# First stage of a fused attention kernel: x normalised channel-major on ScalarE and turned on TensorE, weights scaled on ScalarE, first value loads moved into the stage

## The chip, the cores and the metric

The kernel runs on the 8 cores of one Trainium2 chip, four cores per image of a batch of two. Each core computes the attention part for its whole image and, in the last part, its own quarter of the image's tokens. The cores don't wait for each other. The metric is the device time in microseconds (us) of the slowest core. Before the change it is 273.84 us, the median of 3 runs (273.23 to 274.53).

## What is computed

The reference works on x of shape (2, 128, 64, 64): 128 channels (C) and 4096 tokens an image. Cut to what the change touches:

```python
x = _gn(x)                        # group norm: 32 groups of 4 channels, over all tokens
x = x.transpose(0, 2, 3, 1)
r = x                             # the residual is the normalised x
y = _ln(x, g1, be1)               # per token, over the 128 channels
y = _na2d(y, qkv_w, qkv_b, rpb, proj_w, proj_b)   # 7 x 7 neighbourhood attention, 4 heads
y = _ln(y, g2, be2)
y = y @ w1.T + bl1
x = y + r
```

After it come two more normalised linear layers with a residual, a linear attention over the tokens and a mixture of 8 experts with two chosen. The change touches none of these.

## The kernel before

The kernel is a row of blocks. In a block each of the five engines (TensorE, VectorE, ScalarE, GpSimd and the sync queue SP, which only issues DMAs) has its own list of instructions, kept in step by semaphores. At the end of a block all five wait for each other. The first block is the stage of this change (lines 380 to 830). The second does the attention, then follow the linear layers and the last part.

An image is cut into 8 bands (NBLK) of 512 tokens (BLK), each of 4 tiles (T) of 128 tokens. X is the image with the channels on the partitions, in four loads (in_x). xT is the same image with the tokens on the partitions, turned by the host and loaded a second time (in_xt).

The first stage does this:

- VectorE takes the statistics of X (L631), and a short chain over TensorE (L780), VectorE and GpSimd (L529) gives gn_scale and gn_bias, a scale and a bias per channel. TensorE turns them into rows that are spread over all partitions (`wide_rows`).
- GpSimd multiplies a band of xT by the scale (`scaled`, L544) and VectorE adds the bias (`normalised`, L705). The result is rT, the normalised x with tokens on the partitions, which is also the residual.
- VectorE takes the per-token statistics from rT (`stats`, L714 to L722), GpSimd the power -0.5 (L554). Of the normalised tiles yn of a band VectorE makes two (L733) and ScalarE two (L592).
- TensorE turns yn to channels (`turn_y`, L814), ScalarE stores it into Y (L598). TensorE then makes the keys (L347) and the values (L358), which ScalarE stores into KEY (L352) and vtok (L363).
- The weights are scaled by the gains g1, g2 and g4 on VectorE (`gain`, L626) and by g3 on ScalarE (L609); a set of small products on TensorE (L785 to L804) makes bias columns and rows from them (`prep_columns`, `prep_rest`).

The values have to be laid out by neighbourhood, with keys on the partitions. They go through a DRAM tensor: SP writes nine groups in this stage (`values_out`, L369, the tensor `values`), and in the second stage loads them into V, 72 loads of 56 KB each (`load_values`, L311). Write i waits until write i - 4 has landed (VBUFS = 4). A load of a strip 0 first waits for the landing of every write that it reads from:

```python
if s == 0:
    for slot in range(VBUFS):
        groups = (last_group(ch) - slot) // VBUFS + 1
        wait(eng, v_out[slot], 16 * groups)
```

For the first load (rows 0 to 7) last_group is 1, for the second (rows 8 to 15) it is 2.

Before the value writes SP has other work, in this order: the image, the constants (keep), the weights (prep_in), half of xT, a fill of the bias table in DRAM with a large number (far, L466), the other half of xT, twelve writes of columns into the table (L477) and eight reads of the table into `tab` (L482). SP issues in the order of its list: what waits there holds all that stands behind it.

Of the kernel before, what the change touches and what calls it, by code (L numbers as in the profile page):

```python
# [10 lines left out]
ALU = mybir.AluOpType  # L11
# [9 lines left out]
P = 128  # L21
# [5 lines left out]
NK = KR * KC  # L27
# [41 lines left out]
def build(nc, x, xt, kept, prep, rows, rpb, laT, expw, rw, rb, expb, own, out):  # L69
    ctx = ExitStack()  # L70
    with ctx:
# [21 lines left out]
        WIDE = ("scale", "bias", "b1", "b3")  # L93
# [283 lines left out]
        with ExitStack() as mem:  # L377
# [37 lines left out]
            tnb = sb(mem, "tnb", [P, 2, T])  # L415
# [3 lines left out]
            PREP = [ps(mem, f"PREP{i}") for i in range(2)]  # L419
            VP = [ps(mem, f"VP{i}") for i in range(2)]  # L420
            TB = [ps(mem, f"TB{i}") for i in range(2)]
            KP = [ps(mem, f"KP{i}") for i in range(2)]

            wq_be, wk_be, wv_be, w1_be, w3_be, wp_bv, w2_be = (PREP[0][:, a:a + 1] for a in range(7))
            gsum = KP[0][:, 0:2]
            w1c_ps, w3c_ps, wpz_ps = (PREP[1][:, k * P:(k + 1) * P] for k in range(3))
            row_ps = PREP[0][0:1, P:3 * P].rearrange("p (k c) -> p k c", k=2)
            tdram = nc.dram_tensor("bias_table", [QR, 3, QC, 3, HEADS, NK], F32, kind="Internal").ap()
            PICKED = [bank[0:COLS, 0:KC // 2 * (RPBN + 1)].rearrange("p (k n) -> p k n", k=KC // 2) for bank in (VP[0], TB[0])]
# [5 lines left out]
            RPB_TURNED = KP[1][0:SPAN, 0:RPBN]  # L435
# [10 lines left out]
            wide_set, wide_turned, wide_ready, xs_ready = (  # L446
                sem(n) for n in ("wide_set", "wide_turned", "wide_ready", "xs_ready"))
            xt_in = [sem(f"xt_in{c}") for c in range(XTPARTS)]
            y_stats, y_mv, y_ve, y_rstd, y_front_ready, y_turned, y_stored = (
                sem(n) for n in ("y_stats", "y_mv", "y_ve", "y_rstd", "y_front_ready", "y_turned", "y_stored"))  # L450
            y_nb, y_back_ready, rest_done = (sem(n) for n in ("y_nb", "y_back_ready", "rest_done"))
# [3 lines left out]
            def _(sp):  # L455
# [6 lines left out]
                for c in range(XTPARTS):  # L462
                    if c == 2:
                        for n in range(3):
                            part = slice(n * 3 * NK, (n + 1) * 3 * NK)
                            sp.dma_start(tdram.rearrange("a c b r h k -> (a c b r h k)").rearrange("(p n) -> p n", p=P)[:, part],  # L466
                                         far[:]).then_inc(table_steps, 16)
                    part = slice(c * NBLK // XTPARTS, (c + 1) * NBLK // XTPARTS)
                    sp.dma_start(xT[:, part, :], xt[:, part, :]).then_inc(xt_in[c], 16)

# [9 lines left out]
                for s in range(STRIPS):  # L480
                    cc = 0 if s == 0 else 2 if s == STRIPS - 1 else 1
                    sp.dma_start(tab[s % HALF * NQ:(s % HALF + 1) * NQ, s // HALF].rearrange("p r h k -> p (r h k)"),  # L482
                                 tdram[:, cc].rearrange("a b r h k -> a b (r h k)")).then_inc(table_steps, 16)

                for i in range(groups_of(NBLK - 1)[0]):
                    values_out(sp, i, vtok[:, i])

            @block.gpsimd
            def _(pool):
# [48 lines left out]
                def scaled(m):  # L538

                    if m < NBLK:  # L540
                        if m == 0:
                            pool.wait_ge(wide_ready, 1)
                        pool.wait_ge(xt_in[m * XTPARTS // NBLK], 16)
                        nc.gpsimd.tensor_tensor(tiled(rT[:, m, :]), tiled(xT[:, m, :]), wide_row("scale"),  # L544
                                                ALU.mult).then_inc(xs_ready, 1)

                scaled(0)
                scaled(1)
# [7 lines left out]
                pool.wait_ge(wide_ready, 3)  # L556

            @block.scalar
            def _(act):
# [27 lines left out]
                def half_apply(m):  # L587
                    if 0 <= m < NBLK:
                        wait(act, y_nb, m + 1)
                        wait(act, y_turned, m - 1)  # L590
                        for t in range(HT, T):
                            nc.scalar.activation(yn[:, m % 2, tile(t)], rT[:, m, tile(t)], ACT.Identity,  # L592
                                                 bias=tnb[:, m % 2, t:t + 1], scale=trs[:, m % 2, t:t + 1]).then_inc(y_back_ready, 1)

                def store_y(m):
                    if 0 <= m < NBLK:
                        wait(act, y_turned, m + 1)
                        nc.scalar.activation(Y[:, m * BROWS + PADT:(m + 1) * BROWS + PADT, R:R + W],  # L598
                                             TB[m % 2][:].rearrange("p (r c) -> p r c", c=W), ACT.Copy).then_inc(y_stored, 1)

                for n, part in enumerate((slice(0, 1), slice(1, 2), slice(2, len(WIDE)))):
                    act.wait_ge(wide_turned, n + 1)
                    nc.scalar.activation(wide_rows[:, part, :].rearrange("p k n -> p (k n)"),
                                         (KP, TB, VP)[n][1][:, part.start * P:part.stop * P],
# [1259 lines left out]
```

## Time and profile before

| | us |
|---|---|
| median of 3 runs | 273.84 |
| the profiled execution, its own time | 274.83 |
| its span, slowest core (7) | 273.0 |
| spans of the 8 cores | 269.4 to 273.0 |
| TensorE busy | 228.5 (84%) |
| VectorE busy | 192.8 (71%) |
| ScalarE busy | 174.7 (64%) |
| GpSimd busy | 152.8 (56%) |

Times in the trace count from the start of the core's span. PE is TensorE (PEld its weight loads), DVE VectorE, ACT ScalarE, POOL GpSimd, SP the sync queue; a q behind a name is the engine's sequencer, which issues DMAs and waits. A row of the order of time gives start, duration, engine, line, operation, what is written and read, and how many such instructions are merged in it. Instructions of an engine overlap a little, so what one takes is best read from its start to the next one's start. The first stage runs from the start to 56.5 us. A matmul of 32-bit numbers is two records.

### The profile page before, as it was taken

The numbers are of one execution on the slowest core, as the hardware profiler recorded it, in microseconds if no ns is written. First come the engines' busy times: TensorE is split into PE (matmuls) and PEld (weight loads), VectorE is DVE, ScalarE is ACT, GpSimd is POOL, SyncE is SP. The second block draws the span as 40 slices with busy tenths as digits, with TensorE's granted clock in tenths as the row PEclk, the third lists the DMA queues.
The fourth block names the chain that finished last, engine by engine and source line by source line (L and its number), as shares of the span: only waits on it lengthen the run. The fifth ranks groups of instructions, "written<-read, shape, count | busy, mean of one in ns | idle before, by whom it ended". The sixth has DMA issues, their size and how long they took to land. (4 is left out here: it accounts for less than half of the span.)

```text
span 273.0 us, 9118 instructions; the slowest of 8 cores (269.4 to 273.0 us)
## 1 busy us (share of the span) xinstructions
PE 228.5 (84%) x3186; PEld 168.7 (62%) x3186; DVE 192.8 (71%) x1010; ACT 174.7 (64%) x523; POOL 152.8 (56%) x208
## 2 busy tenths in 40 slices
PE   0266598978999999899998888949998887999994
PEld 0264385726686868586867675829887764854341
DVE  0779988245677878878888675885878734766984
ACT  1021288949997978778799945846886555253643
POOL 4264794039667888878797862584544530021453
PEclk9999999999999999999999999997999997999988
DMA  6994135442333322410000000000000000000002
GB/s 141 286 326 140 45 129 174 134 123 74 107 104 87 86 81 76 151 31 4 2 6 4 4 2 0 2 1 1 2 0 4 0 0 0 2 1 0 1 0 78
DMA packets 18867, 16.44 MB, mean 60 GB/s; under 512 B 2869, under 2 KB 17158, under 8 KB 18822
## 3 DMA queue, kind: packets, MB, share of 16 engines
q1 hardware_dynamic: 18688, 15.86, 19.9%
q8 instruction: 25, 0.41, 0.6%
q14 instruction: 20, 0.16, 0.2%
q10 hardware_dynamic: 134, 0.02, 0.1%
HBM read 11.66 MB, written 4.20 MB: 58 GB/s over the span
## 5 line engine op out<-in xcount | busy, mean ns | idle before, releaser
L1020 ACT ACTIVATE E<-S,smin 128x140 f32<-128x140 f32 x128 | 51.1, 404 | 4.4 <-DVE smin L956 3.7
L912 POOL TENSOR_TENSOR FR<-E,erec 128x280 f32<-128x280 f32 x64 | 41.5, 654 | 17.6 <-DVE erec L965 17.1
L169 POOL TENSOR_TENSOR rs<-ve,halfneg 128x4 f32<-128x4 f32 x32 | 33.0, 1030 | 29.9 <-DVE ve L161 29.7
L1087 PE MATMUL PP<-keep,FR 128*112 128x128 f32 (+2 forms) x256 | 36.2, 278 | 3.9 <-DVE PT L945 2.2
L956 DVE CUSTOM_DVE_ANT_0 S<-SP,tab 128x140 f32<-128x140 f32 x128 | 33.0, 295 | 8.1 <-PE SP L1073 7.6
L945 ACT ACTIVATE PT<-PP 112x512 f32<-112x512 f32 x48 | 28.3, 590 | 14.8 <-PE PP L1087 14.8
L1087 PEld LDWEIGHTS PP<-keep,FR 128*112 128x112 f32 (+2 forms) x256 | 26.7, 127 | 12.8 <-issue 6.8
L1073 PE MATMUL SP<-KEY,Q 32*32 32x140 f32 x1024 | 23.4, 288 | 2.5 <-PEq L377 1.2
L1020 ACT ACTIVATION_READ_ACCUMULATOR E<-S,smin 128x1 f32 x128 | 24.5, 192 | 0.0
L1073 PEld LDWEIGHTS SP<-KEY,Q 32*32 32x32 f32 x1024 | 14.0, 103 | 13.1 <-issue 10.8
L965 DVE RECIPROCAL erec<-esum 128x2 f32<-128x2 f32 x64 | 10.2, 160 | 13.0 <-ACT E L1020 12.3
L1102 PE MATMUL OP<-PT,V 112*32 112x64 f32 x1024 | 17.6, 220 | 1.3 <-issue 1.3
L1102 PEld LDWEIGHTS OP<-PT,V 112*32 112x32 f32 x1024 | 15.1, 110 | 4.2 <-issue 4.0
L554 POOL TENSOR_TENSOR trs<-tve,halfneg 128x4 f32<-128x4 f32 x8 | 8.4, 1048 | 10.8 <-DVE tve L722 10.8
L1471 POOL TENSOR_TENSOR half<-prod 128x256 f32<-128x256 f32 x8 | 5.8, 730 | 15.0 <-ACT prod L1509 15.0
L1465 POOL TENSOR_TENSOR rs<-ve,halfneg 128x4 f32<-128x4 f32 x2 | 2.0, 1008 | 21.1 <-DVE ve L1585 21.1
L237 ACT ACTIVATE att<-rT,nb,rs 128x128 f32<-128x128 f32 x32 | 13.7, 484 | 0.0
L358 PEld LDWEIGHTS VP<-WV,Y 128*112 128x112 f32 x72 | 9.7, 191 | 4.1 <-issue 4.0
L158 DVE BATCH_NORM_AGGREGATE mvs<-bn 128x2 f32<-128x6 f32 x128 | 11.8, 153 | 0.2 <-issue 0.2
L279 DVE SCALAR_TENSOR_TENSOR xT<-Z,rs,xT 128x128 f32<-128x128 f32 x28 | 7.9, 344 | 5.2 <-PE Z L184 3.4
L631 DVE BATCH_NORM_STATS2 stat<-att 128x6 f32<-128x512 f32 x8 | 5.1, 685 | 8.7 <-DMA att<-in_x 8.7
L945 DVE COPY PT<-PP 112x512 f32<-112x512 f32 x16 | 10.9, 684 | 0.4 <-PE PP L1087 0.4
(321 smaller groups left out, 602.6 us busy)
## 6 DMA issues: line engine op xcount, KB each, us to landing
V<-values SPq DMA_DIRECT2D x72, 56.0 KB
att<-in_x SPq DMA_DIRECT2D x4, 512.0 KB, 8.9
xT<-in_xt SPq DMA_DIRECT2D x4, 512.0 KB, 13.3
values<-vtok SPq DMA_DIRECT2D x9, 224.0 KB, 3.0
tab<-bias_table SPq DMA_DIRECT2D x8, 210.0 KB
bias_table<-far SPq DMA_DIRECT2D x3, 210.0 KB
EW<-in_expw SPq DMA_DIRECT2D x1, 512.0 KB
out<-oT SPq DMA_DIRECT2D x4, 128.0 KB, 1.8
```

The costliest lines, as they stand in the source:

```text
L158: inc(nc.vector.bn_aggr(mvs[k][:, d, t, :], bn[k][:, d, t, :]), f"mv{k}")
L169: inc(nc.gpsimd.tensor_tensor(rs[k][:, m, :], ve[k][:, m % 2, :], halfneg[:], ALU.pow), f"rs{k}")
L237: inc(nc.scalar.activation(xn[:, m % 2, tile(t)], rT[:, m, tile(t)], ACT.Identity, bias=nb[3][:, m, t:t + 1], scale=rs[3][:, m, t:t + 1]), ...
L358: ins = nc.tensor.matmul(bank[0:CHK, tile(n)], Yflat[:, j * CHK:(j + 1) * CHK], WV[:], start=True, stop=True)
L912: nc.gpsimd.tensor_tensor(frames[:, g % DEEP], E[:, g % DEEP], erec[:, g % DEEP, :].unsqueeze(2).broadcast_to([P, 2, NK]), ALU.mult).then_ ...
L945: ins = nc.scalar.activation(dst, src, ACT.Copy) if on_act(g) else nc.vector.tensor_copy(dst, src)
L956: nc.vector.tensor_tensor_reduce(S[:, g % DEEP, t, :], SP[h][:, t * NK:(t + 1) * NK], tab[:, g // HEADS % 2, row_class(m, t), h, :], 1.0, ...
L965: nc.vector.reciprocal(erec[:, g % DEEP, :], esum[:, g % DEEP, :]).then_inc(rec_done, 1)
L1020: nc.scalar.activation(E[:, g % DEEP, t, :], S[:, g % DEEP, t, :], ACT.Exp, bias=smin[:, g % DEEP, t:t + 1], scale=-1.0, accum_out=esum[:, ...
L1073: ins = mm(SP[h][j * NQ:(j + 1) * NQ, t * NK:(t + 1) * NK], Q[hs, m % 2, 2 * s + t, :], KEY[hs, r0:r0 + KR, s * QC:s * QC + KC], start=Tru ...
L1087: ins = nc.tensor.transpose(PP[g % 2][0:keys_in, at:at + P], FR[:, g % DEEP, begin:begin + keys_in], ident)
L1102: ins = mm(OP[hs, 2 * NQ * s:2 * NQ * (s + 1)], V[:, m + c, s, hs], PT[:, (HEADS * n + h) % PTS, c, :, j * NQ:(j + 1) * NQ], start=c == 0, ...
```

## The change

It changes the first stage only, and the first 12 value loads.

- The normalised x is now made with channels on the partitions: ScalarE applies gn_scale and gn_bias to a band of X in one instruction (`affine`), TensorE turns the band into one of three banks TR (`turn_r`), and VectorE takes the per-token statistics from the bank. VectorE alone makes the four normalised tiles of a band, from the bank.
- GpSimd's scaling of xT stays, since rT is the residual, but it is made later, after the power for band m + 2, and nothing in this stage reads it. rT no longer holds gn_bias: the bias is added to b1, which is added to rT in the second stage.
- The weights are scaled on ScalarE (`scale_weight`), between the first affines.
- TensorE's list is written in another order: keys follow in the same round, values of band k - 1 ahead of keys of band k, and PREP, TB and KP have one bank each instead of two.
- On SP the fill with far goes ahead of all of xT, value write 0 stands between the fourth and the fifth read of the table, and the first 12 value loads stand in this stage, two ahead of each of the value writes 3 to 8. The second stage begins with load 12.

The core of the diff:

```diff
@@ sync queue @@
                 sp.wait_ge(pool_set, 1)
-                for c in range(XTPARTS):
-                    if c == 2:
-                        for n in range(3):
...
+                for n in range(3):
+                    part = slice(n * 3 * NK, (n + 1) * 3 * NK)
+                    sp.dma_start(tdram.rearrange("a c b r h k -> (a c b r h k)").rearrange("(p n) -> p n", p=P)[:, part],
+                                 far[:]).then_inc(table_steps, 16)
...
+                for c in range(XTPARTS):
+                    tokens_in(c)
...
                 sp.wait_ge(table_steps, TABLE_OUT)
-                for s in range(STRIPS):
...
-                for i in range(groups_of(NBLK - 1)[0]):
+                for s in range(HALF):
+                    table_in(s)
+                values_out(sp, 0, vtok[:, 0])
+                for s in range(HALF, STRIPS):
+                    table_in(s)
+                values_out(sp, 1, vtok[:, 1])
+                values_out(sp, 2, vtok[:, 2])
+                for i in range(3, groups_of(NBLK - 1)[0]):
+                    for n in range(2 * (i - 3), 2 * (i - 2)):
+                        load_values(sp, *value_loads[n])
                     values_out(sp, i, vtok[:, i])
@@ GpSimd @@
                 for m in range(NBLK):
                     wait(pool, y_ve, m + 1)
-                    wait(pool, y_front_ready, HT * (m - 1))
-                    wait(pool, y_back_ready, HT * (m - 1))
+                    wait(pool, y_ready, T * (m - 1))
                     nc.gpsimd.tensor_tensor(trs[:, m % 2, :], tve[:, m % 2, :], halfneg[:], ALU.pow).then_inc(y_rstd, 1)
-                    scaled(m + 2)
+                    if m >= 2:
+                        scaled(m - 2)
+                scaled(NBLK - 2)
+                scaled(NBLK - 1)
@@ ScalarE @@
-                def half_apply(m):
...
+                def affine(m):
+                    if m < NBLK:
+                        nc.scalar.activation(X[:, m * BLK:(m + 1) * BLK], X[:, m * BLK:(m + 1) * BLK], ACT.Identity,
+                                             bias=gn_bias[:], scale=gn_scale[:]).then_inc(r_made, 1)
+                def scale_weight(dst, src, g):
+                    nc.scalar.activation(dst, src, ACT.Copy, scale=vec[:, VI[g]:VI[g] + 1]).then_inc(w_scaled, 1)
...
                 for k in range(NBLK):
                     store_y(k)
+                    affine(k + AHEAD)
+                    if k == 0:
                         act.wait_ge(cols_done, 6)
+                        widened(2, slice(1, len(WIDE)), VP[1])
+                    if k:
+                        for i in groups_of(k - 1):
                             store_v(act, VP[i % 2], i, vtok[:, i])
+                    if k < NBLK - 1:
+                        store_k(act, KP, k)
@@ VectorE @@
-                def normalised(m):
...
                         for t in range(T):
-                            nc.vector.bn_stats(tstat[:, d, t, :], rT[:, m, tile(t)]).then_inc(y_stats, 1)
+                            nc.vector.bn_stats(tstat[:, d, t, :], TR[m % 3][:, tile(t)]).then_inc(y_stats, 1)
...
-                        for t in range(HT):
-                            nc.vector.tensor_scalar(yn[:, d, tile(t)], rT[:, m, tile(t)],
+                    for t in range(T):
+                        nc.vector.tensor_scalar(yn[:, d, tile(t)], TR[m % 3][:, tile(t)],
@@ TensorE @@
+                def turn_r(m):
+                    if m < NBLK:
+                        pe.wait_ge(r_made, m + 1)
+                        wait(pe, y_ready, T * (m - 2))
+                        for t in range(T):
+                            ins = nc.tensor.transpose(TR[m % 3][:, tile(t)], X[:, m * BLK + t * P:m * BLK + (t + 1) * P], ident)
+                        ins.then_inc(r_turned, 1)
@@ second stage, sync queue @@
                 for n, (ch, s) in enumerate(value_loads):
+                    if n < 2 * (LATE_GROUPS[0] - 3):
+                        continue
```

Two places show the order. On SP, from the column writes to the end of the stage (columns, tab: the bias table; vtok: value groups; V: their loads), before:

```order
L477 DMA bias_table<-columns 24x4x98 x12
L482 DMA tab<-bias_table 32x1x1680 x8
L369 DMA values<-vtok 112x4x128 x9
L377 UNCONDITIONAL_BRANCH
L874 UNCONDITIONAL_BRANCH
L311 DMA V<-values 112x1x128 x20
```

Here no load of V stands ahead of the stage's end, the branch of L377. The same place of SP's list after the change:

```order
L488 DMA bias_table<-columns 24x4x98 x12
L479 DMA tab<-bias_table 32x1x1680 x4
L369 DMA values<-vtok 112x4x128
L479 DMA tab<-bias_table 32x1x1680 x4
L369 DMA values<-vtok 112x4x128 x2
L311 DMA V<-values 112x1x128 x2
L369 DMA values<-vtok 112x4x128
L311 DMA V<-values 112x1x128 x2
L369 DMA values<-vtok 112x4x128
```

The first two loads of V now stand behind value writes 1 and 2 and ahead of write 3; four more pairs and writes follow in the same way up to the branch.

On TensorE, from the first turn of a normalised band on (TB: bank of the turned yn, KP: keys, VP: values), before:

```order
L814 MATMUL TB<-keep,yn 128x128 x8
L347 MATMUL KP<-Y,WK 128x512
L358 MATMUL VP<-WV,Y 112x128 x4
L814 MATMUL TB<-keep,yn 128x128 x4
L347 MATMUL KP<-Y,WK 128x512
L358 MATMUL VP<-WV,Y 112x128 x8
```

All small products of the weights stand ahead of these rows there. After the change (TR: turned x, PREP: small products):

```order
L825 MATMUL TB<-keep,yn 128x128 x4
L777 MATMUL TR<-keep,att 128x128 x4
L806 MATMUL PREP<-w1g,keep 128x128
L807 MATMUL PREP<-w3g,keep 128x128
L808 MATMUL PREP<-bvc,keep 128x1
L770 MATMUL VP<-keep,wide_in 128x128 x2
L347 MATMUL KP<-Y,WK 128x512
L825 MATMUL TB<-keep,yn 128x128 x4
L777 MATMUL TR<-keep,att 128x128 x4
L358 MATMUL VP<-WV,Y 112x128 x4
L347 MATMUL KP<-Y,WK 128x512
```

The small products moved in behind the first turn, a group of turns of x stands in each of the rounds 0 to 4, and the keys of a band follow its turn in the next round at the latest.

## Rows read from the trace of the kernel before

**Rows 1.** The cores: span and mean granted TensorE clock.

```profile
core 7: 273.0 us, clock 0.976
```

**Rows 2.** Waits of SP, 36 to 57 us: total, times, longest.

```profile
SPq L66 <- DMA values<-vtok: 6.3, 3, 5.7
SPq L377 <- PEq L377: 0.2, 1, 0.2
```

**Rows 3.** Order of time, 55 to 56.5 us: start, duration, instruction.

```profile
55.25 0.58 ACT L363 ACTIVATE vtok<-VP 112x512 f32<-112x512 f32 x1
...
55.86 0.30 SPq L369 DMA_DIRECT2D values<-vtok  x1
```

**Rows 4.** The same of TensorE, 52 to 60 us.

```profile
52.15 0.63 PE L814 MATMUL TB<-keep,yn 128*128 128x128 f32 x4
52.61 1.04 PE L347 MATMUL KP<-Y,WK 128*128 128x512 f32 x2
53.49 1.03 PE L358 MATMUL VP<-WV,Y 128*112 128x128 f32 x8
54.36 1.03 PE L190 MATMUL TB<-keep 128*128 128x512 f32 x2
56.58 1.26 PE L1073 MATMUL SP<-KEY,Q 32*32 32x140 f32 x64 [1.19 <-PEq L377]
...
59.64 0.72 PE L1073 MATMUL SP<-KEY,Q 32*32 32x140 f32 x32 [0.62 <-DVE smin L956]
```

**Rows 5.** The same of VectorE and GpSimd, 17 to 32 us.

```profile
17.21 3.87 DVE L626 TENSOR_SCALAR w1g<-prep_in,keep 128x128 f32<-128x128 f32 x1
...
18.52 2.47 POOL L544 TENSOR_TENSOR rT<-xT,wide_rows 128x512 f32<-128x512 f32 x2
...
29.33 0.67 DVE L705 TENSOR_TENSOR rT<-rT,wide_rows 128x512 f32<-128x512 f32 x1
30.04 0.87 DVE L714 BATCH_NORM_STATS2 tstat<-rT 128x6 f32<-128x128 f32 x4
...
31.30 0.15 DVE L729 SCALAR_TENSOR_TENSOR tnb<-tmv,trs 128x4 f32<-128x4 f32 x1
31.38 0.60 DVE L733 TENSOR_SCALAR yn<-rT,tmv,trs 128x128 f32<-128x128 f32 x2
31.89 0.68 DVE L705 TENSOR_TENSOR rT<-rT,wide_rows 128x512 f32<-128x512 f32 x1
```

**Rows 6.** The same of SP, 20 to 65 us.

```profile
20.78 5.83 SPq L477 DMA_DIRECT2D bias_table<-columns  x12
29.28 5.25 SPq L482 DMA_DIRECT2D tab<-bias_table  x8
...
56.61 8.40 SPq L311 DMA_DIRECT2D V<-values  x12
```

**Rows 7.** A stretch: engines' busy time, PEclk, DMA share, GB/s.

```profile
31.30:38.00 6.70, 5.48 (x20) 4.20 (x21) 6.46 (x32) 4.21 (x9) 5.97 (x5) 1.00 0.24 100
```

**Rows 8.** Value writes, 37 to 44 and 49 to 56.5 us.

```profile
L369 SPq DMA_DIRECT2D values<-vtok x4: 317/370/2583, 37.7 to 43.7; - x4
...
DMA to landing us min/median/max: 8.2/10.2/12.1
...
L369 SPq DMA_DIRECT2D values<-vtok x5: 305/305/352, 49.8 to 55.9; - x5
...
DMA to landing us min/median/max: 2.6/2.9/3.0
```

**Rows 9.** Waits of SP over the whole span.

```profile
SPq L482 <- DMA bias_table<-columns: 2.7, 1, 2.7
SPq L477 <- DMA bias_table<-far: 2.1, 1, 2.1
```

**Rows 10.** Order of time of core 4's TensorE, 27 to 33 us.

```profile
27.88 0.60 PE L814 MATMUL TB<-keep,yn 128*128 128x128 f32 x4
31.73 1.09 PE L814 MATMUL TB<-keep,yn 128*128 128x128 f32 x4 [3.25 <-ACT yn L592]
```

More of the change, by code:

```diff
@@ L91, in build @@
         gn_bias = sb(ctx, "gn_bias", [P, 1])
-        WIDE = ("scale", "bias", "b1", "b3")
+        WIDE = ("scale", "b1", "b3")
         wide_rows = sb(ctx, "wide_rows", [P, len(WIDE), P])
@@ L585, in split_biases, with widened @@
                         nc.scalar.activation(bias3[64:65, :, :], bres[:, 1], ACT.Copy).then_inc(split_done, 1)
-                def half_apply(m):
[L588 to L593, printed above, removed]
+                def affine(m):
[4 more added lines that the diff above has]
+                    nc.scalar.activation(dst, src, ACT.Copy, scale=vec[:, VI[g]:VI[g] + 1]).then_inc(w_scaled, 1)
+                def widened(n, part, bank):
+                    act.wait_ge(wide_turned, n)
+                    nc.scalar.activation(wide_rows[:, part, :].rearrange("p k n -> p (k n)"),
+                                         bank[:, part.start * P:part.stop * P], ACT.Copy).then_inc(wide_ready, 1)
                 def store_y(m):
@@ L611, in _ @@
-                for k in range(NBLK + 1):
-                    half_apply(k)
-                    if k == 2:
+                                             TB[:].rearrange("p (r c) -> p r c", c=W), ACT.Copy).then_inc(y_stored, 1)
+                act.wait_ge(gn_done, 1)
+                affine(0)
+                affine(1)
+                act.wait_ge(kept_in, 16)
+                act.wait_ge(prep_ready, 16)
+                scale_weight(WK[:], wqkv_in[:, 1, :], "g1")
+                scale_weight(WV[:], wqkv_in[:, 2, :], "g1")
@@ new lines, in _ @@
+                affine(2)
+                widened(1, slice(0, 1), TB)
+                act.wait_ge(q_scale, 1)
+                nc.scalar.activation(WQ[:], wqkv_in[:, 0, :], ACT.Copy, scale=g1q[:]).then_inc(w_scaled, 1)
+                scale_weight(w1g[:], w123_in[:, 0, :], "g2")
+                scale_weight(w3g[:], w123_in[:, 2, :], "g4")
+                affine(3)
+                scale_weight(W2[:], w123_in[:, 1, :], "g3")
+                act.wait_ge(pool_set, SET_ALL)
+                for k in range(NBLK):
+                    store_y(k)
+                    affine(k + AHEAD)
+                    if k == 0:
@@ new lines, in _, with prep_weights @@
+                turn_r(1)
+                turn_r(2)
+                def prep_weights():
+                    pe.wait_ge(w_scaled, 6)
+                    pe.wait_ge(cols_done, 6)
+                    mm(w1c_ps, center, w1g[:], start=True, stop=True)
+                    mm(w3c_ps, center, w3g[:], start=True, stop=True)
+                    mm(wp_bv, WP, bvc[:], start=True, stop=True).then_inc(prep_made, 1)
+                    pe.wait_ge(wide_set, 3)
+                    pe.wait_ge(column_steps, PICK_COPIED)
+                    widened(1, VP[1])
+                    widened(2, VP[1]).then_inc(wide_turned, 1)
@@ L820, in _ @@
+                    if k == 0:
+                        prep_weights()
+                    if k == 3:
                         pe.wait_ge(rows_done, 2)
-                        queries(pe, PREP[0], 0)
+                        queries(pe, PREP, 0)
                     if k:
-                        wait(pe, y_stored, k)
-                        wait(pe, k_stored, k - 2)
-                        keys(pe, KP[(k - 1) % 2], k - 1)
                         for i in groups_of(k - 1):
-                            pe.wait_ge(wide_ready, 3)
+                            pe.wait_ge(wide_ready, 2)
@@ L828, in _ @@
                             wait(pe, v_stored, i - 1)
                             values(pe, VP[i % 2], i)
-                warm(TB[0])
+                    if k < NBLK - 1:
+                        wait(pe, y_stored, k + 1)
+                        wait(pe, k_stored, k)
+                        keys(pe, KP, k)
+                    if k == 1:
+                        prep_rows()
+                warm(TR[0])
         with ExitStack() as mem:
```

194 lines of the change are left out of this document (73 added, 121 removed).

## The prediction

> **What bounds the kernel now.** I read the cores first, then the waits, then the order of time of the first stage engine by engine, and last the DMAs. Core 7 is the slowest [rows 1], and the sum below is made on it. The chain of waits that ended last lies wholly in the last stage, so it says nothing about the stage that changes. What the first stage is worth is read from where it ends: every engine leaves it together. The sync queue (SP) stood only 0.2 us at its exit [rows 2], so it was the last, or next to it, to arrive: ScalarE stores its last value group from 55.25 to 55.83, SP issues its write at 55.86 for 0.30 us, and TensorE starts the second stage at 56.58 [rows 3, 4]. SP's arrival at 56.16 costs 0.42 us more until that start.
>
> Up to there the engines work in step. VectorE takes 2.56 us for a band (29.33 to 31.89), and lost the start: its product for w1g took 3.87 us from 17.21, to 21.08, and GpSimd's two scalings beside it ended at 20.99 [rows 5]. That is the stretch the change goes after.
>
> The DMAs tell a second story. The eight reads of the bias table (tab) are issued from 29.28, and only about a quarter of the DMA engines is busy behind them, 100 GB/s [rows 6, 7]. The value writes issued meanwhile, from 37.7 to 43.7, take 12.1 down to 8.2 us to land; the five from 49.8 on take 2.9 [rows 8]. The first lands at 37.7 + 12.1 = 49.8 and the fourth at 43.7 + 8.2 = 51.9, so 0.7 us apart, however far apart they were issued: they stand behind the table and then go off one by one. The table is through at about 49.8 - 0.7 = 49.1, which is 19.8 us after its first issue. SP itself stood 5.7 us for such a landing [rows 2]. In this kernel that costs nothing, since no compute engine waits for it.
>
> A page of the Trainium skill explains the quarter. DMA: Bandwidth & Descriptors, section "Why a DMA increments its semaphore by 16 and not by 1", says that a DMA runs on the largest number of engines up to 16 that divides the slowest dimension of both its sides; the table's source has 4 there, which makes 4 engines of 16, and the trace's share of 0.24 agrees.
>
> **The compute side, part by part.** After the change VectorE's part of a band is statistics (30.04 to 31.30, 1.26 us) and four products at 0.255 us (two take 31.38 to 31.89) [rows 5]: 1.26 + 1.02 = 2.28 us against 2.56. The bias addition, the small offset and five weight products leave it. Reading a bank instead of SBUF is not in these rows; I take no difference, bounds 0 and +0.1 us a product. ScalarE loses two products a band and gains one affine of 512 columns, which I price at 0.7 us, an estimate above the 0.58 us of its store of 512 columns [rows 3], and the six weight products, which lie ahead of the first stored band. TensorE gains 32 transposes, eight groups of four at 0.46 us (52.15 to 52.61) [rows 4]. GpSimd's scaling only moves, and has no reader in this stage any more.
>
> The start: gn_bias and the widening are done by 17.2, where w1g stands now [rows 5]. Affine 0.7, the first turn 0.9 at the slow rate, two statistics 2.5, one set of products 1.0, and 0.3 of hand-overs: TensorE turns the first normalised band at about 22.6. From there TensorE is the busiest. Slow part: two turns at 0.88 (twice the 0.46 less its start), eight small records at 0.22 and keys at twice 0.88, 5.3 us, to 27.9. Fast part: 11 turns at 0.46, 9 value groups at 0.87 (53.49 to 54.36), 6 keys at 0.88 (52.61 to 53.49), queries 0.88 and six small records at 0.12, 19.8 us, to 47.7 [rows 4]. The last store follows, 1.5 us after the last value group as now (54.36 to 55.83) [rows 3, 4], and ScalarE has two rounds of small bias copies there: I take 50, bounds 49 and 52. By compute alone the stage would end some 5.8 us sooner.
>
> **The queue side.** Here the change adds a wait. SP now issues the first twelve value loads between value writes 2 and 8, and the very first of them waits for writes 0 and 1 to have landed, the second for write 2. Behind them on SP stand the other loads and the six last value writes, and behind SP stands the end of the stage.
> 1. When the table starts. The twelve column writes are issued from 20.78, after a wait of 2.1 us for the fill with far; the columns themselves were made at 20.78 - 2.1 = 18.7 [rows 6, 9]. Far now goes ahead of the image, so I take those 2.1 us as gone. The twelve issues (5.83 us) and the landing (2.7 us) stay [rows 6, 9]: the table starts at 29.28 - 2.1 = 27.2. If the column writes queue behind the image, it stays at 29.3.
> 2. When writes 1 and 2 land. Write 0 now stands in the middle of the table, 0.7 us. The table is through at 27.2 + 19.8 + 0.7 = 47.7, write 1 lands at 48.4, write 2 at 49.1. Both are issued near 35, long before, and that doesn't help them.
> 3. What SP still has to do. Twelve loads took 8.40 us [rows 6], six writes about 0.35 us each, 2.1 us. SP is done at 48.4 + 8.4 + 2.1 = 58.9, eight us after ScalarE, and TensorE starts the second stage at 58.9 + 0.4 = 59.3, against 56.6: +2.7 us. Bounds: +0.7 (writes 1 and 2 land 2 us sooner) and +4.8 (the table starts at 29.3).
> 4. What the idle time costs. TensorE now stands from about 48 to 59. After 3.25 us of idle time core 4's four transposes took 1.09 us where four of the same had taken 0.60 just before [rows 10]: that is the 1.2 against the 2.4 GHz level by their durations, though the granted clock of such stretches is shown as 1.00 [rows 7]. The second stage would begin slow. Its first 3.06 us of TensorE (56.58 to 59.64) hold 2.4 us of work [rows 4] that would double, and 0.6 us of waiting that could absorb some. I take +1.3, bounds 0 and +3.3. TensorE: Matmul & The Clock Gate of the Trainium skill, section "What's actually happening", calls the throttled state the default that activity releases, which agrees with core 4's rows.
>
> That twelve loads leave the second stage gives nothing back: in the trace no engine waits there for a load of V, SP issues its loads without hindering anyone, and its work ends well before the stage does.
>
> **Sum.** The profiled execution took 274.83 us, its span 273.0. 274.83 + 2.7 + 1.3 = 278.8. It was 0.99 us above the median of 273.84, so I predict 277.8.
>
> **Rivals.**
> - *The compute side sets the end* (faster). Its place is the same barrier: it holds if the first load finds writes 0 and 1 landed. Then SP keeps up, since two loads and a write are 1.75 us against 2.3 us and more a band, and the stage ends 5.7 us sooner: 274.83 - 5.7 - 0.99 = 268.1. For it speaks all of the compute side. Against it that four writes in a row stood behind the table. It decides from the landing of write 1: at 45.7 the stage is even, at 40 or below all 5.7 us are there. It wants the table drained twice as fast, or the queue not to be in order.
> - *The queue holds the stage, but the cold start costs nothing*: 276.5. For it: the first scores are followed by waits for VectorE.
> - *The table starts no earlier*: 277.8 + 2.1 = 279.9. For it: column writes now follow the whole image in one queue.
> - *GpSimd's scaling holds VectorE's products, as it did w1g*: six bands by up to 1.24 us (two scalings took 2.47 [rows 5]), 7.4 us on VectorE. It would end near 51, still under SP's 58.9: no change of the sum.
> - *TensorE stays at the slow rate*: 19.8 more would put its end at 67.5, and about 286. It decides only if the rate rises later than about 37; TensorE has no pause of 3 us from 22.6 on, so I hold it unlikely.
>
> **How the numbers follow.** Queue bound in any form, with or without the cold start and the later table, 0.70 (275.3 to 281). Compute bound 0.16 (267 to 270.5). Something between, writes landing a few us sooner than I think, 0.10 (270.5 to 275.3). Slow rate or worse 0.04. The likeliest case's own range is 275.3 to 281; the range that leaves out no more than two in ten is 270.5 to 281. About 0.5%, 1.4 us, is what a measurement of this kernel tells from no change. Faster by more (under 272.5) has the 0.16 and a part of the middle, 0.20; within it (to 275.2) 0.07; slower 0.73.
>
> **What would show it.** In the changed profile: value writes 1 and 2 take over 10 us to land; the first load of V is issued near 48 and the last value write near 58.5; ScalarE's last store of the stage ends near 50; SP's wait at the exit is the shortest of all; GpSimd, TensorE and ScalarE stand 8 us and more there; the first scores take twice 1.26 us. The start is right if the first turn of a normalised band comes near 22.6. I am wrong if the first load of V goes out before 45, which makes the change a gain.

## The result and the profile after

The changed kernel takes 281.71 us (median of 4 runs, 281.0 to 285.02) against 274.18 us (median of 4) for the kernel before on the same chip. The ratio is 1.031, 95% interval 1.021 to 1.042: slower, by 7.5 us. One of the four runs of the kernel before, 281.58 us, fell in a slower state of the chip and, like all such runs, is left out of the ratio; the other three have the median of 273.84 us, from which the difference is 7.9. I had predicted 277.8 us with a range of 270.5 to 281.0, so the sign was right and the size fell out of the range.

The cores first. The profiled execution took 281.0 us, and core 7 is again the slowest, 6.2 us longer than before [rows 1]:

```profile
core 7: 279.2 us, clock 0.947
```

The waits of SP on this core from 24 to 64 us (total, times, longest) come next, since the prediction put the end of the stage there:

```profile
SPq L66 <- DMA values<-vtok: 12.5, 1, 12.5
SPq L479 <- DMA bias_table<-columns: 3.5, 1, 3.5
SPq L369 <- ACT vtok L363: 2.7, 2, 2.4
SPq L377 <- PEq L377: 0.2, 1, 0.2
```

One wait of 12.5 us for value writes to land now stands where three of 6.3 us in all stood [rows 2]. SP's order of time shows what it holds:

```profile
28.34 2.68 SPq L479 DMA_DIRECT2D tab<-bias_table  x4
31.07 0.53 SPq L369 DMA_DIRECT2D values<-vtok  x1
31.64 2.54 SPq L479 DMA_DIRECT2D tab<-bias_table  x4
34.23 3.72 SPq L369 DMA_DIRECT2D values<-vtok  x2
50.55 1.49 SPq L311 DMA_DIRECT2D V<-values  x2
52.09 0.56 SPq L369 DMA_DIRECT2D values<-vtok  x1
52.70 1.35 SPq L311 DMA_DIRECT2D V<-values  x2
...
60.74 1.36 SPq L311 DMA_DIRECT2D V<-values  x2
62.21 0.51 SPq L369 DMA_DIRECT2D values<-vtok  x1
```

Nothing is issued between 38 and 50.55. Then come six rounds of two loads and a write, about 2 us each, and SP reaches the end of the stage at 62.7. The landing of the three early value writes, issued from 31.1 to 35.6:

```profile
DMA to landing us min/median/max: 10.0/15.5/16.3
```

The other engines were through long before. ScalarE's last store, and TensorE:

```profile
50.42 0.59 ACT L363 ACTIVATE vtok<-VP 112x512 f32<-112x512 f32 x1
```

```profile
23.08 0.64 PE L825 MATMUL TB<-keep,yn 128*128 128x128 f32 x4 [2.20 <-DVE yn L736]
...
49.37 1.03 PE L190 MATMUL TR<-keep 128*128 128x512 f32 x2
63.13 1.96 PE L1094 MATMUL SP<-KEY,Q 32*32 32x140 f32 x64 [12.73 <-PEq L377]
65.02 2.08 PE L327 MATMUL QP<-Y,WQ 128*128 128x512 f32 x2
...
72.48 1.04 PE L358 MATMUL QP<-WV,Y 128*112 128x128 f32 x8
```

TensorE stands 12.73 us at the exit, where it stood 1.19 [rows 4]. The first scores take 1.96 us for what took 1.26, and a matmul of queries 2.08, where one of the same size took 1.04 [rows 4]. The granted clock of the two stretches, from the table by stretches (engines' busy time, then PEclk, DMA share, GB/s):

```profile
63.00:72.00 9.00, 8.87 (x136) 4.45 (x137) 3.68 (x26) 4.47 (x19) 5.30 (x8) 0.50 0.31 88
72.00:85.00 13.00, 12.48 (x313) 9.58 (x312) 8.06 (x53) 12.51 (x51) 9.55 (x14) 1.00 0.22 60
```

0.50 is the 1.2 GHz level, for some 9 us after the idle time. The prediction's sentence that such stretches are shown as 1.00 is wrong of this one: here the record shows it. It also set core 4's slow row [rows 10] beside core 7's clock [rows 7]. On core 4 the granted clock was 0.50 from 31.7 to 34.0 us. On core 7 the same four transposes took 1.08 us at 32.52, and there the record does show 1.00.

The order of time of VectorE shows the new work on the banks:

```profile
31.65 0.87 DVE L722 BATCH_NORM_STATS2 tstat<-TR 128x6 f32<-128x128 f32 x4
...
32.92 1.37 DVE L736 TENSOR_SCALAR yn<-TR,tmv,trs 128x128 f32<-128x128 f32 x4
34.21 1.53 DVE L744 TENSOR_TENSOR bres<-brow,bhi 1x384 f32<-1x384 f32 x1
```

Beside the last of these, on GpSimd:

```profile
34.06 1.27 POOL L558 TENSOR_TENSOR rT<-xT,wide_rows 128x512 f32<-128x512 f32 x1
```

Statistics, small steps and four products now take 2.56 us a band (31.65 to 34.21), as long as a band took before.

### The profile page after: what moved, and what is told of

It is laid out like the page before. It is cut to its first block and busy times, and to the rows that moved or that the text cites. A ratio compares the mean times of both kernels' runs of the same rounds, so it can differ in the third digit from the quotient of the medians.

```text
span 279.2 us, 9167 instructions; the slowest of 8 cores (274.7 to 279.2 us)
## 1 busy us (share of the span) xinstructions
PE 229.5 (82%) x3215; PEld 170.4 (61%) x3215; DVE 189.0 (68%) x1005; ACT 176.0 (63%) x519; POOL 151.5 (54%) x208
## 5 line engine op out<-in xcount | busy, mean ns | idle before, releaser
L966 ACT ACTIVATE PT<-PP 112x512 f32<-112x512 f32 x48 | 28.3, 590 | 13.7 <-PE PP L1108 13.7
L1094 PE MATMUL SP<-KEY,Q 32*32 32x140 f32 x1024 | 24.6, 306 | 12.7 <-PEq L377 12.7
L1094 PEld LDWEIGHTS SP<-KEY,Q 32*32 32x32 f32 x1024 | 14.6, 109 | 24.5 <-issue 22.0
L564 POOL TENSOR_TENSOR trs<-tve,halfneg 128x4 f32<-128x4 f32 x8 | 8.1, 1008 | 12.2 <-DVE tve L729 12.2
L213 DVE SCALAR_TENSOR_TENSOR rT<-QP,rs,rT 128x128 f32<-128x128 f32 x24 | 6.8, 344 | 6.2 <-PE QP L184 5.6
L929 POOL MEMSET FR<- 128x574 f32 x5 | 2.9, 577 | 14.7 <-POOLq L377 14.7
```

Of the source, the lines that this page charges most:

```text
L966: ins = nc.scalar.activation(dst, src, ACT.Copy) if on_act(g) else nc.vector.tensor_copy(dst, src)
L1094: ins = mm(SP[h][j * NQ:(j + 1) * NQ, t * NK:(t + 1) * NK], Q[hs, m % 2, 2 * s + t, :], KEY[hs, r0:r0 + KR, s * QC:s * QC + KC], start=Tru ...
```

## The experiments

Ratios are to the kernel before, run on the same chip. Where a mean over the eight cores is given, it is worked out from each core's row of the same kind.

**1. The loads alone.** The kernel before, with only SP's twelve loads moved: this tells whether the queue does the harm without any of the new computation.

```diff
                 for i in range(groups_of(NBLK - 1)[0]):
+                    if i >= 3:
+                        for n in range(2 * (i - 3), 2 * (i - 2)):
+                            load_values(sp, *value_loads[n])
                     values_out(sp, i, vtok[:, i])
```

The second stage begins with load 12, as in the changed kernel.

> The kernel before, with only the twelve loads of V moved into the first stage, two ahead of each of the value writes 3 to 8. Theory: the queue alone does the harm. Write 2 lands near 50.4 in the mean of the cores, the first loads go out then, six rounds of 2.0 us follow, SP is done near 62 and the second stage starts near 62.5 instead of 56.3; the cold start costs 2 us more: 282 us. Rival (the compute part of the change does harm as well, so that the queue alone is worth less): below 279.

It took 283.95 us, ratio 1.037 (1.031 to 1.043), 10.1 us slower than before, 2.2 more than the changed kernel had taken and 1.9 more than I had expected. On core 3, the slowest, the first load waits and the second stage begins late and slow:

```profile
50.84 1.49 SPq L311 DMA_DIRECT2D V<-values  x2
...
62.50 0.51 SPq L369 DMA_DIRECT2D values<-vtok  x1
```

```profile
53.05 1.03 PE L190 MATMUL TB<-keep 128*128 128x512 f32 x2
63.42 1.96 PE L1078 MATMUL SP<-KEY,Q 32*32 32x140 f32 x64 [9.34 <-PEq L377]
```

The position of the loads in SP's list does all of the harm by itself. The compute side's gain is missing here, and the time is longer still.

**2. The loads back, and the computation alone.** The first kernel is the changed one with the twelve loads back at the start of the second stage. The second also puts far back behind the image's second half, and all eight table reads ahead of value write 0, so that only the computation is changed.

```diff
-                    for n in range(2 * (i - 3), 2 * (i - 2)):
-                        load_values(sp, *value_loads[n])
                     values_out(sp, i, vtok[:, i])
```

> The changed kernel with its twelve early loads of V put back to the start of the second stage; everything else of the change stays. Theory (queue): the stage ended late because the first load waits for value writes 1 and 2, which stand behind the bias table. Without the loads SP still has to wait for the landing of write 1 (50.5 us) before it may issue write 5, so it issues writes 5 to 8 between 50.5 and about 52.5, and TensorE starts the second stage near 53 instead of 63.1 on the slowest core: about 270.5 us, faster than before by 3 to 4 us. Rival (the compute part of the change is slower, too, or its new order of the DMAs is): the second stage starts at 56 or later and the time is 274 or more.

> The changed kernel with SP's list as before the change: far behind the first half of xT, all eight reads of the table in a row, nine value writes, all loads of V in the second stage. Theory: ScalarE ends its last value store near 51, as in the changed kernel, but write 5 must wait for write 1 to land (near 49.7), write 6 for 2, so SP ends near 53 and the second stage starts near 53.5: 271 to 273. Rival (ScalarE and TensorE gain nothing when the DMAs stand as before): 274 or more.

They took 273.09 us (ratio 0.994, 0.990 to 0.998) and 273.10 us (0.998, 0.996 to 1.000). The first missed its 270.5 by 2.6 us; the second lies at the upper end of its 271 to 273. Yet the second stage begins 2.5 and 3.8 us sooner than before (mean of the cores 53.8 and 52.5, against 56.3). Part of it is lost again right there. Cores 3, 6 and 1 of the computation alone:

```profile
53.09 1.49 PE L1085 MATMUL SP<-KEY,Q 32*32 32x140 f32 x64 [2.59 <-PEq L377]
54.51 2.08 PE L327 MATMUL QP<-Y,WQ 128*128 128x512 f32 x2
```

```profile
52.70 1.96 PE L1085 MATMUL SP<-KEY,Q 32*32 32x140 f32 x64 [3.86 <-PEq L377]
```

```profile
52.50 1.25 PE L1085 MATMUL SP<-KEY,Q 32*32 32x140 f32 x64 [2.05 <-PEq L377]
```

TensorE waits at the exit for SP, whose last writes are held by earlier ones that have yet to land (7.5 us in five waits on core 3). Where it waits 3.86 us it starts slow; where it waits 2.59 its granted clock falls to 0.50 within the first us, so that the scores take 1.49 us and the queries behind them 2.08; where it waits 2.05 it runs at full speed. The time is that of the slowest core. From the second stage's first score to ScalarE's first store of an attention result, core 3 takes 22.9 us and core 1 takes 20.3. A start at full speed is not always kept. Core 0, after a wait of 2.17 us, takes 1.25 us for its first scores, but its granted clock falls to 0.50 some 1.2 us after the stage's start and stays there for about 6.8 us, and it takes 21.5 us:

```profile
52.00:62.00 10.00, 9.56 (x151) 5.33 (x151) 4.75 (x34) 5.85 (x25) 6.56 (x11) 0.66 0.46 126
```

The same fall came after shorter waits too, as on core 6 of the kernel before, which waited 1.23 us and took 21.6. So the length of the wait alone does not say which cores lose time.

The second stage begins 1.8 us behind ScalarE's last value store on the mean (50.7 to 52.5). Some 0.8 of it is there also in kernels in which the queue does not hold the stage (0.77 before, 0.85 in experiment 6), so the queue held the stage by about 1.0 us, and what follows the wait cost up to 2.6 us more. The profiled execution of the second took 270.84 us, 2.3 us under its own median, so how much of the rest varies from run to run stays open.

**3. Far late.** The changed kernel with only the fill with far put back behind half of xT: it tells what step 1 of the prediction's queue side is worth.

```diff
                 def tokens_in(c):
+                    if c == 2:
+                        for n in range(3):
...
+                                         far[:]).then_inc(table_steps, 16)
```

> The changed kernel with the fill far back behind the first half of xT. The prediction took it that far in front starts the table 2.1 us sooner. Theory now: it starts the column writes about 2.3 us sooner, but these then stand behind the whole of xT and land later, so that the table starts in the mean at about the same time (28.8 us in three runs with far in front, 28.5 before): the time stays at 281.7 within 1 us. Rival (my prediction's step is right and the changed kernel has its 2 us): slower by 2 us, 283.7.

It took 283.75 us, ratio 1.035 (1.031 to 1.039), 2.0 us more than the changed kernel had in its run. That is what the rival, my prediction's own step, expected, and not the theory, which had no change. The intervals of the ratios overlap (1.025 to 1.033 for the changed kernel's second run), so the size is uncertain. And the trace does not bear the 2 us out as a constant: the table starts at 29.4 here (mean of the cores), at 27.1 in the changed kernel's run, at 27.9 in its second run and between 28.1 and 29.2 in the seven other runs that have far in front. In all of them the columns go out 2.5 to 3.2 us sooner than in the kernel with far late (21.0), and then wait longer to land: 2.8 to 5.9 us by core and run, against 1.7 to 3.9 with far late and 1.3 to 2.9 before. On core 7 with far late the wait is short:

```profile
SPq L479 <- DMA bias_table<-columns: 1.7, 1, 1.7
```

The columns are issued sooner, but presumably stand behind the image's last part now; no run separates this from other causes. Over the nine runs with far in front the table starts at 28.4, over the five with far behind (before among them) at 28.8: it brings 0.4 us, and 2.3 at best.

**4. The table in another layout.** The DRAM tensor has its dimensions in another order, so that the slowest dimension of a read's source is 32 instead of 4; what is stored and read is the same. The reads cover all rows of the table in one stride. The column writes and GpSimd's copies that order the columns follow the new order.

```diff
-            tdram = nc.dram_tensor("bias_table", [QR, 3, QC, 3, HEADS, NK], F32, kind="Internal").ap()
+            tdram = nc.dram_tensor("bias_table", [QR, QC, 3, 3, HEADS, NK], F32, kind="Internal").ap()
...
-                                 tdram[:, cc].rearrange("a b r h k -> a b (r h k)")).then_inc(table_steps, 16)
+                                 tdram[:, :, cc].rearrange("a b r h k -> (a b) (r h k)")).then_inc(table_steps, 16)
```

It was tried in three kernels: the changed one, the changed one with the loads back, and the kernel before.

> The changed kernel with the bias table laid out in another order of its dimensions in DRAM, so that one read of it has 32 rows as the slowest dimension on both sides instead of 4 on the one and 32 on the other. The early loads stay in the first stage. Theory (queue): a read then runs on 16 engines instead of 4, the table is through soon after its last issue (near 34 us), value writes 1 and 2 land about 3 us after their issue, the first load of V goes out near 38 and SP is done with the last write about 0.5 us after ScalarE's last value store: the second stage starts near 52 and the time is about 269.5. Rival (the loads of V themselves are too much for SP, whatever the landing): the second stage starts at 56 or later, 274 or more. Rival (the reads were not slow for the number of engines): nothing moves, 281.5.

> As e3_wide_table, with the twelve loads back in the second stage. Theory: nothing waits for the loads of V in the second stage, so moving them early brings nothing: the time is that of e3_wide_table within 0.5 us, about 269.5. Rival (early loads help the second stage): e3_wide_table is faster than this one by 1 us or more.

> The kernel before, with the bias table laid out so that a read of it runs on 16 engines instead of 4 (the edit of e3_wide_table alone). Theory: in the kernel before nothing that sets the end of the first stage waits for the table, so the value writes land sooner, SP's 5.7 us of waiting go, and the stage still ends with ScalarE's last value store: no change, 274.3 us within 0.5%. Rival (the table's long drain cost time before the change already, by the DMAs it holds up): faster by 1.5 us or more.

The results are, in this order, 271.32 us (0.989, 0.984 to 0.995), 270.04 us (0.984, 0.979 to 0.990) and 276.08 us (1.011, 1.003 to 1.019). With the layout alone the changed kernel turns from 7.5 us slower to 3 us faster. The stretch of the table's reading, the waits of SP and its first load of V, on core 4 of the changed kernel with the new layout:

```profile
31.00:38.00 7.00, 7.00 (x48) 5.24 (x46) 6.69 (x30) 5.07 (x10) 2.82 (x3) 1.00 0.93 233
```

```profile
SPq L66 <- DMA values<-vtok: 6.1, 1, 6.1
```

```profile
41.94 1.54 SPq L311 DMA_DIRECT2D V<-values  x2
43.53 0.45 SPq L369 DMA_DIRECT2D values<-vtok  x1
44.04 1.37 SPq L311 DMA_DIRECT2D V<-values  x2
```

The DMA share is 0.93, where core 4 of the changed kernel had 0.45 in the same stretch. In the kernel before, where hardly any value write falls into it, the layout alone takes core 7's share from 0.24 [rows 7] to 0.98, and what is moved from 100 to 219 GB/s. So four times as many engines are busy, but the table drains only about twice as fast. Write 1 lands at 39.7 (mean of the cores) where it landed at 48.8, that is 11 us after the table's start instead of 22; I had expected the first load near 38, and the time of 271.32 is 1.8 us above the 269.5 that I had expected with it. A round on SP takes 1.9 us on this core with either layout. The rival "compute sets the end" had asked for exactly this, the table drained twice as fast. The loads in the first stage still cost more than they bring: with them moved back the kernel takes 1.3 us less, though I had expected no difference beyond 0.5 us.

In the kernel before, the layout is no gain: the second stage begins at 56.0 instead of 56.3, since no compute engine waited for the table there. That it measures some 1% slower was not expected. Two of its four runs took 277.8 us, the other two 274.1 and 274.35, as before; the profiled execution is one of these, so its trace can't say why the other two are longer. That stays open.

**5. Dummies ahead of the second stage.** Twelve further unused matmuls keep TensorE busy while SP is late. It was run twice, the second time beside the changed kernel on one chip.

```diff
-                warm(TR[0])
+                warm(TR[0], 13)
```

> The changed kernel with thirteen dummy matmuls of 512 columns at the end of TensorE's first stage instead of one, which keep TensorE busy for some 11 us while it waits for SP. Theory: the cold start of the second stage costs about 2 us (the first attention store came 7.1 us later than before in the mean of the cores, the start of the stage only 4.9 us). With the dummies the start stays where it is, the first scores take 1.26 us instead of 1.96, and the time falls by about 2 us to 279.5. Rival (those 2 us come from elsewhere, as from the DMAs of the second stage): 281.5.

> The changed kernel once more, beside the same with the twelve further dummy matmuls. Each theory expects 281.5 us, ratio 1.03; the trace gives the start of the table's reading and of the second stage on this chip, to be set against the kernel with the dummies.

> The changed kernel with twelve more dummy matmuls ahead of the second stage, beside the changed kernel on the same chip. The earlier run's second stage began 1.7 us later than in the changed kernel's run, from a later table start, which hid the effect. My theory: the cold start of TensorE costs 2 us, so with equal starts this kernel takes 279.5 us, 2 us less than the changed kernel of this call. Rival: nothing is gained, since the second stage then draws a lower granted clock later: equal within 0.7 us.

The first run gave 282.05 us, the pair 281.41 us against 281.50 us: no gain by the time, so both my figures for the kernel with the dummies, 279.5, missed. The trace says why. Core 0 of the changed kernel's second run, then core 0 and core 7 of the kernel with the dummies beside it:

```profile
62.55 1.96 PE L1094 MATMUL SP<-KEY,Q 32*32 32x140 f32 x64 [11.16 <-PEq L377]
```

```profile
50.16 11.37 PE L190 MATMUL TR<-keep 128*128 128x512 f32 x26
62.34 1.25 PE L1094 MATMUL SP<-KEY,Q 32*32 32x140 f32 x64 [0.80 <-PEq L377]
```

```profile
63.19 1.95 PE L1094 MATMUL SP<-KEY,Q 32*32 32x140 f32 x64 [4.09 <-PEq L377]
65.08 2.08 PE L327 MATMUL QP<-Y,WQ 128*128 128x512 f32 x2
```

Five cores are idle for 1.2 us or less and reach their first attention store 20.3 to 20.4 us after the stage's start, against 22.2 to 23.5 in the run without dummies. On core 7, the slowest, the dummies ran out 4.09 us too soon: it starts slow all the same, takes 22.1 us, and it sets the time. Cores 5 and 6, idle for 2.02 and 2.60 us, start at full speed, fall to a granted clock of 0.50 within two us and take 21.3 and 21.5 us. So the cold start costs about 2.2 us on a core (mean 22.7 against 20.5; 0.8 to 3.1 by core in the changed kernel, against the 20.3 of an undisturbed start), and dummies of a fixed length did not remove it from the core that counts. The rival, that a warm start is paid back by a lower granted clock later, is borne out at most in part: with starts that are equal within 0.1 us the cores are 1.8 us ahead at the first attention store and 1.0 us at the end of the program (mean span 276.6 against 277.6 us). Whether the 0.8 between is more than scatter is not shown.

**6. The best version.** The changed kernel with the new layout and the loads back beats both kernels, so I ran it again, beside one in which VectorE's second part of the residual's addition (bres) stands one band later.

```diff
-            SPLIT_AT, REST_AT = {1: 0, 3: 1, 6: 2, 7: 3}, {3: 0, 5: 1}
+            SPLIT_AT, REST_AT = {1: 0, 3: 1, 6: 2, 7: 3}, {3: 0, 6: 1}
```

> The wide table with the loads back in the second stage, and VectorE's second part of the residual's addition (bres, second part) put behind the copy of Y after band 6 instead of after band 5. In the run with the wide table and the loads back, TensorE waited 1.32 us for yn at that place because VectorE's addition took 1.5 us beside GpSimd's scaling. My theory: compute now sets the end of the stage, so removing the wait brings the second stage 0.5 to 1.3 us forward: second stage at about 51.3 (mean of the cores), about 269 us. Rival: the next bank of the value products is held by ScalarE (its copies of 0.6 us each) and the wait only changes its name: 270.0 +- 0.5.

> The wide table with the loads back in the second stage once more, on the same chip as the kernel with the moved addition, so that the two can be compared: 270.0 us, ratio to before 0.985. If the gain over the kernel before is real, the interval lies below 0.99 again; if it was that chip's, it lies about 0.995.

The version took 269.05 us (0.984, 0.981 to 0.987) and with the moved addition 268.70 us (0.982, 0.978 to 0.987). The gain of 1.6% over the kernel before is therefore real; the 0.35 us between the two is less than can be told apart, though TensorE's wait for yn is shorter on seven of the eight cores. The row of it, 24 to 56 us, without and with the move (core 7, core 4; with the move it is 0.2 us on six other cores and 2.4 on core 2):

```profile
PE TB L823 <- DVE yn L734: 1.5, 2, 1.3
```

```profile
PE TB L823 <- DVE yn L734: 0.7, 2, 0.5
```

In this version the queue no longer holds the stage, and TensorE's wait at the exit is 1.46 to 1.47 us on all eight cores, as on core 6:

```profile
52.25 1.25 PE L1090 MATMUL SP<-KEY,Q 32*32 32x140 f32 x64 [1.46 <-PEq L377]
```

## Why the prediction was right in direction and wrong in size

**The mechanism.** It is the one that was forecast: two writes that take 15.5 and 16.3 us to land, the first load held until they had, ScalarE done near 50 (50.4 to 51.0), SP last to arrive, TensorE idle 12.7 us, slow first scores. The times of its signs were off: the first load went out at 50.55 (48), the last write at 62.2 (58.5), and the first scores took 1.96 us instead of twice 1.26. The loads moved alone (experiment 1) show that this needs nothing else of the change. The compute side also came out as worked out: the first turn of a normalised band at 23.1 (22.6), the last store at 51.0 (50, bounds 49 and 52). The affine took 0.80 us, 0.71 from its start to the next one's (0.7), a product from the bank 0.32 us (0.255, bound 0.355).

**Where the sum failed.** 281.71 is 3.9 us above 277.8. Of that, 1.7 is no step: the profiled execution of before lay 0.99 above its median, that of the changed kernel 0.71 below its own. The other 2.2 us are core 7's. The second stage starts at 63.13 instead of 59.3, 3.8 late. It splits so:

- *Step 1, when the table starts*, was missed by 1.1 us (28.3, forecast 27.2). The columns do go out 2.5 us sooner, but wait 3.5 us to land, not 2.7. The rival that they would queue behind the image was half right. Experiment 3 measures it.
- *Step 2, when write 1 lands*, by a further 1.0 us: from the table's start to the first load it took 22.2 us instead of 21.2. Of which part of the transfers I can't say.
- *Step 3, what SP still has to do*, by 1.7 us, and this is the term that was plainly mis-sized. From 50.55 to 62.7 are 12.2 us, and I had 10.5. A write issued between two loads takes 0.51 us, where I had 0.35 from rows in which writes stand alone [rows 8], and the round is 2.0 us, not 1.75.
- *Step 4, the cold start*, by about +0.5 on this core: 22.16 us to the first attention store against 20.33 before is 1.8 us, where I had 1.3, within its bounds of 0 and 3.3. On the mean over the cores it is 2.2.

These make 4.3 us, and the spans differ by only 2.2 more than forecast. The rest of the program, from the first attention store on, gave 2.2 us back on this core (193.9 against 196.1). No term of the sum had that: before, this core ran its last part at a granted clock of 0.90 (225 to 273 us), after at 0.94 (232 to 279 us). So luck hid about half of the error. On the mean over the cores the time from the stage's start to the end is 1.2 us longer than before (215.9 and 214.7), and with dummies it is not longer (214.4).

The bound of +4.8 us for the start combined one late table with exact rounds; three errors of one sign went past it, to +6.55, of which the mis-sized step 3 is the largest. The range's upper end, 281.0, took no account of them together.

**The compute rival's 5.7 us** was too much as well. With the queue put right the second stage begins 4.1 and 5.2 us sooner (52.2, 51.1), and 4.4 and 4.8 us of time are gained; with bres one band later it is 5.6 us in the trace (50.7) and 5.2 in time. One reason is a stall not in my list: VectorE's small additions for the residual bias take 1.53 us beside GpSimd's scaling. The same two took 0.55 and 0.78 us in the kernel before, where no scaling was running when the first began and one ended 0.4 us into the second. The rival that GpSimd holds VectorE's products named the place and the kind, but not the instruction: it struck the additions from SBUF, and not the products, which now come from a bank.

**The engines of a DMA.** The number of DMA engines that the prediction took from DMA: Bandwidth & Descriptors of the Trainium skill, section "Why a DMA increments its semaphore by 16 and not by 1", is now tested by experiment: with 32 instead of 4 in the slowest dimension the DMA share of the kernel before went from 0.24 to 0.98 on core 7. The prediction used the rule to understand the trace only; used the other way, it was the cure.

## What to carry to other kernels

Ahead of a wait that is put into a queue's list, ask not only when its condition is issued but what stands before it in the same DMA queue: here a slow table read of 20 us made early writes land no sooner than late ones, and every issue behind the wait was late too. When a transfer runs on few DMA engines, mend its layout before its neighbours in time are moved; that decided here between 3% slower and 1% faster. And a stage that one engine ends late costs twice: once for the wait, and here about 2 us more for a TensorE that has gone cold in it, on any core where it does.

## What the runs showed of the hardware

- A transfer on a quarter of the DMA engines holds later ones: the changed kernel's value writes, issued from 31 to 36 us, took up to 16.3 us to land on core 7, and at most 7.2 us on any core with the table in the new layout.
- Four times the DMA share was not four times the rate: 0.24 and 100 GB/s became 0.98 and 219 GB/s for the same reads.
- The columns' DMAs, issued sooner, took longer to land by much of what was won (2.8 to 5.9 us, against 1.3 to 3.9 when issued late).
- Issuing the same write took SP 0.305 us among other writes on every core looked at (0, 1, 4 and 7). Between two loads it took 0.51 us on the odd-numbered cores and 0.39 to 0.40 on the even-numbered ones (the last write of the changed kernel).
- An addition of 384 numbers on one partition, both inputs in SBUF, took VectorE 1.53 us while GpSimd scaled, and 0.55 us without; products from a bank beside the scaling took their 0.32 us throughout.
- TensorE came back at the 1.2 GHz level after the idle times shown of 3.86, 4.09, 9.34, 11.16 and 12.73 us (for some 9 us in the last), and at 2.4 GHz after those of 2.05, 1.46 and 0.80 us. In all 14 traces every core that was idle at this place for 3.86 us or more came back at a granted clock of 0.50, which then held for 3.7 to 12 us although TensorE was busy. Cores idle for 2.40 to 3.49 us came back at either level, and some fell from the higher to the lower within the first us, as after the 2.59 us shown.
- A start at 2.4 GHz could be lost again. On 21 cores of these traces, idle for 1.22 to 3.29 us, the granted clock fell to 0.50 between 1 and 2.2 us after the stage's start and stayed there for 6.8 us; the first attention store came after 21.3 to 21.7 us instead of 20.3.
